# A random-feature attention loop: the third chunk's sums and divisors in one projection bank, values a step sooner, and a new order at the end of the feed-forward stage

## The chip, the core and the metric

The kernel runs as one program on one core of a Trainium2 chip. Its engines are TensorE (PE, with its weight loads as PEld), VectorE (DVE), ScalarE (ACT), GpSimd (POOL) and SyncE (SP), which here issues the DMAs. Each follows its own list of instructions in order; they meet through semaphores. The metric is the device time of one execution in microseconds (us), lower is better. TensorE's clock is granted by the chip at one of two levels, 1.2 and 2.4 GHz; the profile gives it as a share of the upper one.

## What is computed

One layer of a graph network on 1250 nodes with 1024 features and 20000 edges. Cut to what matters here:

```
xn = layernorm(x)
x  = x + relu(edge_sum(xn) @ W + b) + attention(xn)
x  = x + ffn(layernorm(x))

attention, 16 heads of 64, 256 random features:
  Q, K, V = heads(xn @ w.T)
  phi(z)  = [cos(z rf.T), sin(z rf.T)] * exp(-|z|^2 / 2) / 16
  KV = phi(K).T V,   K_sum = sum(phi(K))
  out = (phi(Q) KV) / max(phi(Q) K_sum, 1e-6),   then @ wo.T

ffn (ternary weights, activations rounded to 8 bits per row):
  down(silu(gate(x)) * up(x))
```

The output is 1250 x 1024 in fp32.

## The kernel before

Four stages follow each other: the node stage (layer norm, edge products), the attention stage (`attention_stage`, L539), the output projection (`output_stage`), and the feed-forward stage (from L1540 on). The change touches the second and the last.

**Attention** makes eight passes over `j`, one for each pair of heads; seven are one loop body, the last is written out. All of it is transposed: a projection of 128 features by 1250 nodes is cut into the chunks of `CH`, of 500, 500 and 250 nodes. The work of a pass is listed by hand, and each engine walks the same list and does its part of each piece:

- A *key phase* of steps t = 0 to 11, in which TensorE adds up the sums over keys (L1215): the sum of step s stands at t = s + 2 and waits for the split of key features into a high and a low part on VectorE (`kh` L1053, `kl` L1055). The key angles of two steps (`k_angles`, L1193) come every second step. `K_PLAN` (L638) puts pieces of the query projection between them: `("p", m, c, first, end)` is matmuls first to end of 24 (L1159) of projection m (0 query, 1 key, 2 value), chunk c.
- The *threshold products* `("t", n)` (`T_ALL`, L1128): squared norms of the queries, whose exponentials (ScalarE, L855) scale the result. Called T below; they end a key phase.
- A *query phase* of steps i = 0 to 6, listed in `Q_PLAN` (L648): query angles (L1234), the products `("out", c, m)` of query features with the sums (L1258), their division `("d", c, part)` on VectorE (L1032 to L1042), and between them the key and value projections of the next pass, its norms `("n", 1)`, its weights `("w", m)`, its values `("v", c)` and its first key angles `("k",)`. A value piece is transposed by TensorE (L1168), scaled and split by VectorE (L975 to L980).

Eight PSUM banks are in use: three `gen` for projections, thresholds and values, three `fea` for angles, two `acc` for the key sums and, after them, for numerators and divisors of the products. The `gen` banks are taken in turn: `READ` (L689) lists who reads each use last, and `free` (L1090) makes TensorE wait for the reader of three uses ago. At the start of a pass (g < 3) it waited also for the last value split, `s_vl` at j * 3 + 3 (L1100). `output` (L1241) waits, in chunks 1 and 2, until the chunk before has been divided, as they share `acc`; the first key sum of a pass waits for the last division (`s_ot`, L1211). `product_banks` (L730) says where a product goes.

ScalarE rounds the angles (L876), takes sines and cosines (L887, L888) and copies projections (L841 to L845). VectorE takes the remainders (`remainder`, L1005), the splits, and the divisions. SyncE stores a pass's result (L764) and loads weights.

**The feed-forward stage** handles ten tiles of 125 rows in steps (`tiles`, L1630): a step does the edge sums of one tile (L1930), the gate and up product of the tile before (L1963 transposes, L1973), and the down product of the one before that (L1949, L1957; result L1852, stored by L1675). In each engine's list the down part stands ahead of the gate and up part. The last two steps have no edge sums: one with both parts, one with the last down part.

Of the kernel before, what the change touches and what calls it, by code (L numbers as in the profile page):

```python
# [19 lines left out]
TR = 125  # L20
NT = N // TR
# [517 lines left out]
def attention_stage(nc, xt_scr, wq, wk, wv, rf, o_scr, wide, wo, early):  # L539

    with ExitStack() as ctx:  # L541
# [3 lines left out]
        def sem(name):  # L545
# [21 lines left out]
              for s in range(2)]  # L567
# [77 lines left out]
        T_DONE = (1, 3, 4)  # L645

        T_ALL = [("t", n) for n in range(4)]
# [16 lines left out]
                 ("p", 2, 0, 0, MM), ("p", 2, 1, 0, MM), ("p", 2, 2, 0, MM), ("v", 0), ("v", 1), ("v", 2)]  # L664

        def readers(pieces):

            found = []
            for piece in pieces:
                if piece[0] == "p" and piece[4] == MM:  # L670
                    found.append((s_vt, 3, piece[2]) if piece[1] == 2 else (s_lo[piece[1]], 3, piece[2]))
                elif piece[0] == "v":
                    found.append((s_vl, 3, piece[1]))
                elif piece[0] == "t" and piece[1] > 0:
                    found.append((s_qsc, 4, piece[1]))
# [23 lines left out]
        def angle_readers(q_plan):  # L699
# [4 lines left out]
            found += [(s_qsc, 4, 0)]  # L704
# [18 lines left out]
        def use(j, piece):  # L723

            key = {"p": lambda: (s_vt, piece[2]) if piece[1] == 2 else (s_lo[piece[1]], piece[2]),
                   "v": lambda: (s_vl, piece[1]), "t": lambda: (s_qsc, piece[1])}[piece[0]]()
# [3 lines left out]
        def product_banks(j, c):  # L730

            return gen[0:2] if is_last(j) and c == 1 else acc
# [53 lines left out]
        def _(pool):  # L786
# [19 lines left out]
            pool.sem_inc(s_qsc, 4)  # L806
# [126 lines left out]
        def _(dve):  # L933
# [86 lines left out]
            def one_pass(j):  # L1020
                last = is_last(j)

                def divided(c, part):

                    o, size = chunk(c)
                    banks = product_banks(j, c)
                    num, den, scale = banks[0][:, 0:size], banks[1][:, 0:size], ot[:, o:o + size]
                    done = j * 12 + 4 * c
                    if part == 1:
                        dve.wait_ge(s_out, j * 6 + 6 + 2 * c + 2)  # L1030
                        dve.wait_ge(s_qsc, j * 4 + 4 + T_DONE[c])
# [57 lines left out]
        def _(pe):  # L1089
            def free(j, g):  # L1090
# [5 lines left out]
                elif g < 3:  # L1096
# [3 lines left out]
                    pe.wait_ge(s_vl, j * 3 + 3)  # L1100
# [100 lines left out]
            k_angles(0, 0)  # L1201

            def one_pass(j):
                last = is_last(j)
                for t in range(NT + 2):
                    if t >= 2:
                        s = t - 2
                        if s == 0:
                            pe.wait_ge(s_v1, j * 2 + 2)
                            pe.wait_ge(s_vl, j * 3 + 3)  # L1210
                            pe.wait_ge(s_ot, j * 3 + 3)  # L1211
# [29 lines left out]
                def output(c, m):  # L1241

                    size = chunk(c)[1]
                    if m == 0:
                        if c == 0:
                            pe.wait_ge(s_kve, j + 1)
                        elif not last:
                            pe.wait_ge(s_ot, j * 3 + 3 + c)
                        elif c == 1:
# [795 lines left out]
```

## Time and profile before

| what | value |
|---|---|
| median of 3 runs | 1596.37 us (1595.91 to 1597.4) |
| the profiled execution, its own time | 1597.61 us |
| its span, first to last instruction | 1595.8 us |
| TensorE busy | 1374.4 us, 86% |
| VectorE busy | 1060.8 us, 66% |
| ScalarE busy | 715.7 us, 45% |
| mean granted TensorE clock | 0.934 |
| DMA moved | 106.86 MB |

What lies around the span is 1.8 us. Engines work side by side, so the busy times don't add up to the span. A row of the timeline gives start and duration in us, engine, line, operation, the names written and read, sizes and count; in brackets the idle time of the engine just ahead of it and what ended it. The end of a matmul is modelled and overlaps the start of the next, so the distance from start to start is what one costs in a stream.

### The profile page before, as it was taken

The page shows a single profiled execution, that of the slowest core. Times are in us where ns is not written, and L with a number is a line of the kernel's source. Part 1 is how long each engine was busy: PE and PEld are TensorE (multiplying, and loading weights), DVE is VectorE, ACT ScalarE, POOL GpSimd, SP SyncE. Part 2 cuts the span into 40 slices and gives each one's busy share as a digit, 9 for nine tenths or more (in the row PEclk, how much of TensorE's full clock was granted, in tenths as well). Part 3 has the DMA queues.
Part 4 walks back from the last instruction along what each step waited for, and adds up shares of the span by engine and source line. Part 5 has one row for each costly group of instructions (what it writes and reads, how often), then busy time and mean ns, then how long its engine had stood idle before and what let it go on. Part 6 is the DMA issues. An engine that isn't in the chain of part 4 may idle for free. (4 is left out here: it accounts for less than half of the span.)

```text
span 1595.8 us, 27252 instructions
## 1 busy us (share of the span) xinstructions
PE 1374.4 (86%) x8980; PEld 985.1 (62%) x8981; DVE 1060.8 (66%) x1842; ACT 715.7 (45%) x1112; POOL 147.6 (9%) x257
## 2 busy tenths in 40 slices
PE   1998988978989989899898998999659996799993
PEld 1776776766656666566665666666248875566662
DVE  5777776747567495684956849568765666655553
ACT  3223232245546455465554555545610006554453
POOL 4443443410000000000000000000010000000000
PEclk9999999978999999999999999999869997899997
DMA  4212114240000010000100001001154546122211
GB/s 140 87 65 101 62 70 140 94 146 27 1 29 27 13 42 0 26 29 13 43 0 26 29 10 45 0 26 69 40 167 138 161 159 235 69 84 81 63 67 52
DMA packets 50742, 106.86 MB, mean 67 GB/s; under 512 B 16562, under 2 KB 31154, under 8 KB 50324
## 3 DMA queue, kind: packets, MB, share of 16 engines
q1 hardware_dynamic: 50708, 106.43, 19.8%
q8 instruction: 18, 0.29, 0.1%
q14 instruction: 16, 0.13, 0.0%
HBM read 74.17 MB, written 32.25 MB: 67 GB/s over the span
## 5 line engine op out<-in xcount | busy, mean ns | idle before, releaser
L1159 PE MATMUL a_psg<-a_x,a_wt 128*128 128x500 f32 (+1 forms) x1728 | 386.0, 372 | 37.3 <-DVE a_vl L980 29.9
L1159 PEld LDWEIGHTS a_psg<-a_x,a_wt 128*128 128x128 f32 x1728 | 295.8, 197 | 120.3 <-issue 69.8
L876 ACT ACTIVATE a_u<-a_psf,a_cround 125x512 f32<-125x512 f32 (+2 forms) x176 | 107.1, 642 | 120.4 <-PE a_psf L1193 83.7
L409 DVE TENSOR_SCALAR n_ohs<-n_iotas,n_edget 125x1256 bf16<-125x1256 int16 x236 | 130.5, 553 | 43.9 <-issue 29.0
L1258 PE MATMUL a_psa<-a_qf,a_kv 128*64 128x500 f32 (+1 forms) x736 | 142.0, 529 | 12.1 <-ACT a_qf L888 7.9
L1010 DVE SCALAR_TENSOR_TENSOR a_r<-a_u,a_psf 125x512 f32<-125x512 f32 (+2 forms) x176 | 110.2, 626 | 61.2 <-ACT a_u L876 61.2
L887 ACT ACTIVATE a_qf<-a_r 125x512 f32<-125x512 f32 (+2 forms) x176 | 102.6, 583 | 70.6 <-DVE a_u L1013 70.0
L496 PE MATMUL n_psa<-n_ohd,n_ohs 125*128 125x75 bf16 x2320 | 105.2, 204 | 24.8 <-DVE n_ohd L412 18.8
L1505 PE MATMUL o_pso<-a_x,o_oh 128*125 128x512 f32 x480 | 118.7, 408 | 5.5 <-DVE o_oh L1423 5.5
L888 ACT ACTIVATE a_qf<-a_u,a_cquarter 125x512 f32<-125x512 f32 (+2 forms) x176 | 117.2, 666 | 0.0
L316 ACT ACTIVATE n_sums<-n_psa 125x375 f32<-125x375 f32 x100 | 43.0, 482 | 163.0 <-PE n_psa L502 153.5
L496 PEld LDWEIGHTS n_psa<-n_ohd,n_ohs 125*128 125x128 bf16 x2320 | 91.7, 102 | 33.2 <-DVE n_ohd L412 32.0
L1505 PEld LDWEIGHTS o_pso<-a_x,o_oh 128*125 128x125 f32 x480 | 91.7, 193 | 28.5 <-issue 5.6
L1258 PEld LDWEIGHTS a_psa<-a_qf,a_kv 128*64 128x64 f32 x736 | 50.2, 140 | 85.0 <-issue 65.8
L1055 DVE TENSOR_TENSOR a_kl<-a_qf,a_kh 125x1024 fp32r<-125x1024 f32 x80 | 98.0, 1225 | 2.8
L1930 PE MATMUL f_psa<-a_x 125*125 125x512 f32 x360 | 91.1, 403 | 6.0 <-DVE f_z L1844 6.0
L412 DVE SCALAR_TENSOR_TENSOR n_ohd<-n_nodes,n_edget,n_wpart 125x75 bf16<-125x75 f32 x236 | 84.5, 358 | 8.9 <-POOL n_nodes L263 8.9
L1930 PEld LDWEIGHTS f_psa<-a_x 125*125 125x125 f32 x360 | 67.6, 189 | 23.1 <-issue 6.1
L936 DVE TENSOR_TENSOR a_wt<-a_wraw,a_wt 128x1024 fp32r<-128x1024 f32 x26 | 31.6, 1219 | 70.4 <-ACT a_wt L817 70.4
L1382 POOL MEMSET o_zero<- 1x125 bf16 x1 | 0.2, 194 | 838.8 <-POOLq L541 838.8
L477 PE MATMUL n_psy<-a_x 128*125 128x512 f32 x240 | 66.1, 423 | 11.3 <-DVE a_x L431 11.3
L1013 DVE TENSOR_SCALAR a_u<-a_r 125x512 int32<-125x512 int32 (+2 forms) x176 | 70.5, 400 | 6.1
(281 smaller groups left out, 2158.2 us busy)
## 6 DMA issues: line engine op xcount, KB each, us to landing
a_x<-at_scr SPq DMA_DIRECT2D x12, 625.0 KB, 8.8
at_scr<-n_at SPq DMA_DIRECT2D x50, 125.0 KB, 2.0
n_xin<-in_x_dram SPq DMA_DIRECT2D x12, 512.0 KB, 4.4
o_x<-in_x_dram SPq DMA_DIRECT2D x12, 512.0 KB, 4.0
a_x<-x_scr SPq DMA_DIRECT2D x12, 512.0 KB, 4.2
o_of<-o_scr SPq DMA_DIRECT2D x12, 500.0 KB, 5.9
y_scr<-n_y SPq DMA_DIRECT2D x10, 512.0 KB, 2.7
a_wraw<-in_wk_dram SPq DMA_DIRECT2D x10, 512.0 KB, 3.2
```

The lines of the kernel that those rows point to most:

```text
L409: nc.vector.tensor_scalar(oh_s[par][:, h, :], iota_s[:, :], edge_t[:, 0, bass.ds(c, 1)], None, ALU.is_equal)
L412: nc.vector.scalar_tensor_tensor(out=oh_d[par][:, h, :].rearrange("p (m d) -> p m d", m=PARTS), in0=nodes[par][:, :, :], scalar=edge_t[:, ...
L496: ins = nc.tensor.matmul(ps_a[par][j // 5][:, (j % 5) * PARTS * WIN:(j % 5 + 1) * PARTS * WIN], oh_s[par][:, h, j * TR:j * TR + P], oh_d[p ...
L876: nc.scalar.activation(ub[n % 2][0:rows, 0:size], fea[unit(j, n) % 3][0:rows, 0:size], ACT.Identity, bias=c_round[0:rows, 0:1]).then_inc(s ...
L887: nc.scalar.activation(sin_out, rb[n % 2][0:rows, 0:size], ACT.Sin, scale=-TWO_PI)
L888: nc.scalar.activation(cos_out, ub[n % 2][0:rows, 0:size], ACT.Sin, bias=c_quarter[0:rows, 0:1], scale=-TWO_PI).then_inc(s_sc, 1)
L1010: nc.vector.scalar_tensor_tensor(out=r, in0=u, scalar=ROUND, in1=fea[unit(j, n) % 3][0:rows, 0:size], op0=ALU.subtract, op1=ALU.subtract). ...
L1055: nc.vector.tensor_tensor(kl[k][:, :, :], kf[k], kh[k][:, :, :].bitcast(F32), ALU.subtract).then_inc(s_kl, 1)
L1159: ins = nc.tensor.matmul(bank[:, 0:size], wt[:, m, pw, k, :], xa[:, px, k, o:o + size], start=(n == 0), stop=(n == MM - 1))
L1258: ins = nc.tensor.matmul(product_banks(j, c)[part][rows, 0:size], kv[:, h, f, DH * part:DH * part + DH], qf[:, h, f, 0:size], start=(f == ...
L1505: ins = nc.tensor.matmul(ps_o[2 * s + b], oh[s][:, po, k, :], wt[:, pw, k, b * 512:(b + 1) * 512], start=(a == 0 and k == 0), stop=(a == 2 ...
L1930: ins = nc.tensor.matmul(ps_a[m][:, :], pa[s][:, j, :], py[:, j, m * 512:(m + 1) * 512], start=(a == 0 and j == 0), stop=(a == 2 and j == ...
```

## The change

In the attention stage: the first chunk of the next query projection goes into steps 0 to 2 of the key phase in three pieces of 8 matmuls (it took steps 0 to 4), the second into steps 3 to 7, the third into steps 8 to 10; step 11 has no piece. The threshold products are three pieces, not four. The value pieces move one step forward in the query phase (also ahead of the first pass, in `START`). Numerators and divisors of the third chunk, 250 columns each, share one `gen` bank, so `("out", 2, 0)` counts as a use of a bank, and no longer waits for the division of the second chunk; the first key sum of a pass waits for the division of the second chunk only. The wait for the last value split at the start of a pass goes; the first projection waits for the second split through `READ`. At the end of the feed-forward stage, in the step with gate and up but no edge sums, every engine does the gate and up part ahead of the down part (VectorE the result after the gate's four operations), and the last tile's store is issued in four DMAs, two for each half of the columns, of 112 and 13 rows.

```
-        K_PLAN = [[("p", 0, 0, 0, 5)], [("p", 0, 0, 5, 10)], [("p", 0, 0, 10, 15)], [("p", 0, 0, 15, 20)],
-                  [("p", 0, 0, 20, MM)],
+        K_PLAN = [[("p", 0, 0, 0, 8)], [("p", 0, 0, 8, 16)], [("p", 0, 0, 16, MM)],
                   [("p", 0, 1, 0, 5)], [("p", 0, 1, 5, 10)], [("p", 0, 1, 10, 15)], [("p", 0, 1, 15, 20)],
-                  [("p", 0, 1, 20, MM)], [("p", 0, 2, 0, 12)], [("p", 0, 2, 12, MM)]]
+                  [("p", 0, 1, 20, MM)], [("p", 0, 2, 0, 8)], [("p", 0, 2, 8, 16)], [("p", 0, 2, 16, MM)], []]
-        T_COLS = [(0, 500), (500, 250), (750, 250), (1000, 250)]
+        T_COLS = [(0, 500), (500, 500), (1000, 250)]
...
-                  [("p", 2, 1, 0, 12), ("out", 1, 1), ("d", 1, 1), ("d", 1, 2), ("p", 2, 1, 12, MM)],
-                  [("d", 1, 3), ("v", 0), ("p", 2, 2, 0, MM), ("out", 2, 0), ("w", 0)],
-                  [("v", 1), ("out", 2, 1), ("d", 2, 1), ("k",), ("v", 2), ("d", 2, 2), ("d", 2, 3), ("w", 2)]]
+                  [("p", 2, 1, 0, 12), ("v", 0), ("out", 1, 1), ("d", 1, 1), ("d", 1, 2), ("p", 2, 1, 12, MM)],
+                  [("d", 1, 3), ("p", 2, 2, 0, MM), ("v", 1), ("w", 0), ("out", 2, 0)],
+                  [("v", 2), ("out", 2, 1), ("d", 2, 1), ("k",), ("d", 2, 2), ("d", 2, 3), ("w", 2)]]
...
-                 ("p", 2, 0, 0, MM), ("p", 2, 1, 0, MM), ("p", 2, 2, 0, MM), ("v", 0), ("v", 1), ("v", 2)]
+                 ("p", 2, 0, 0, MM), ("p", 2, 1, 0, MM), ("v", 0), ("p", 2, 2, 0, MM), ("v", 1), ("v", 2)]
...
+                elif piece == ("out", 2, 0):
+                    found.append((s_ot, 3, 2))
...
-            return gen[0:2] if is_last(j) and c == 1 else acc
+            if c == 2:
+                bank = gen[use(j, ("out", 2, 0)) % 3]
+                return bank[:, 0:chunk(2)[1]], bank[:, chunk(2)[1]:2 * chunk(2)[1]]
+
+            banks = gen if is_last(j) and c == 1 else acc
+            return banks[0][:, 0:chunk(c)[1]], banks[1][:, 0:chunk(c)[1]]
...
                     pe.wait_ge(sem_, j * per + n + 1)
-                    pe.wait_ge(s_vl, j * 3 + 3)
...
             k_angles(0, 0)
+            pe.wait_ge(s_vl, 2)
...
-                            pe.wait_ge(s_ot, j * 3 + 3)
+                            pe.wait_ge(s_ot, j * 3 + 2)
...
+                        elif c == 2:
+                            free(j, use(j, ("out", 2, 0)))
                         elif not last:
-                            pe.wait_ge(s_ot, j * 3 + 3 + c)
+                            pe.wait_ge(s_ot, j * 3 + 4)
...
-                if down:
+                if down and isinstance(b, int) and b == NT - 1:
+
+                    for m in range(2):
+                        sp.wait_ge(s_o, b * 2 + 1 + m)
+                        for lo, hi in ((0, 112), (112, TR)):
+                            sp.dma_start(out[b * TR + lo:b * TR + hi, m * 512:(m + 1) * 512],
+                                         o[s][lo:hi, m * 512:(m + 1) * 512]).then_inc(s_st[s], 16)
+                elif down:
                     sp.wait_ge(s_o, b * 2 + 2)
...
+                last = gate_up and not edges
...
+                if last:
+                    qt_copy()
                 if down:
                     act.wait_ge(s_hv, b * H_STEPS + 4)
...
+                if last:
+                    results()
                 if gate_up:
                     hs(nc.vector.tensor_scalar(dqh[:, 0:1], hmax[:, 0:1], wsc[0:TR, 2:3], None, ALU.mult))
...
+                if gate_up and not edges:
+                    gate_up_product()
+                    down_product()
```

## Rows read from the trace of the kernel before

**Rows 1.** Busy times in the attention passes: us, five engines, PEclk, DMA.

```profile
380.00:1120.00 740.00, 693.47 (x3781) 464.26 (x3781) 511.96 (x776) 406.88 (x692) 0.00 (x0) 0.97 0.07 23
```

**Rows 2.** The view of waits, TensorE, 370 to 1120 us: total us, times, longest us.

```profile
PE a_psg L1159 <- DVE a_vl L980: 29.9, 7, 4.5
...
PE a_psa L1215 <- DVE a_kl L1055: 4.3, 15, 0.5
```

**Rows 3.** The timeline of VectorE, from product (1,1) to the key phase's end.

```profile
657.93 0.69 DVE L1032 TENSOR_TENSOR a_psa<-a_psa,a_ot 128x500 f32<-128x500 f32 x1 [2.98 <-PE a_psa L1258]
...
665.17 0.17 DVE L970 CAST a_vh<-a_exp 125x20 fp32r<-125x20 f32 x1
...
667.55 1.22 DVE L936 TENSOR_TENSOR a_wt<-a_wraw,a_wt 128x1024 fp32r<-128x1024 f32 x1
...
679.29 1.23 DVE L1055 TENSOR_TENSOR a_kl<-a_qf,a_kh 125x1024 fp32r<-125x1024 f32 x1
...
692.12 0.67 DVE L958 TENSOR_TENSOR a_qt<-a_psg,a_qt 128x500 fp32r<-128x500 f32 x1
...
703.25 1.23 DVE L1055 TENSOR_TENSOR a_kl<-a_qf,a_kh 125x1024 fp32r<-125x1024 f32 x1
```

**Rows 4.** The timeline of TensorE, key phase of the pass before that.

```profile
579.78 0.40 PE L1215 MATMUL a_psa<-a_kh,a_vh 125*65 125x512 f32 x1
...
603.08 0.45 PE L1215 MATMUL a_psa<-a_kh,a_vh 125*65 125x512 f32 x1 [0.24 <-DVE a_kl L1055]
...
604.52 1.55 PE L1159 MATMUL a_psg<-a_x,a_wt 128*128 128x250 f32 x12
...
609.65 1.08 PE L1128 MATMUL a_psf<-a_sq,a_hones 128*128 128x500 f32 x2 [0.83 <-ACT a_sq L843]
```

**Rows 5.** The timeline of TensorE, end of that pass's query phase.

```profile
661.18 0.70 PE L1168 MATMUL a_psg<-a_ident,a_vt 128*125 128x128 f32 x4
...
665.31 1.91 PE L1258 MATMUL a_psa<-a_qf,a_kv 128*64 128x250 f32 x16 [0.60 <-DVE a_ot L1042]
...
669.61 0.96 PE L1193 MATMUL a_psf<-a_bd,a_kt 64*125 64x256 f32 x12
...
675.23 2.45 PE L1159 MATMUL a_psg<-a_x,a_wt 128*128 128x500 f32 x5 [4.23 <-DVE a_vl L980]
```

**Rows 6.** Busy times, from a pass's first projection to its first sum.

```profile
473.83:478.66 4.83, 4.83 (x22) 3.52 (x22) 4.73 (x6) 1.21 (x3) 0.00 (x0) 0.66 0.07 14
573.77:579.78 6.01, 6.00 (x23) 4.48 (x24) 5.87 (x8) 2.00 (x5) 0.00 (x0) 0.52 0.21 62
```

**Rows 7.** The timelines of TensorE and VectorE ahead of the first pass.

```profile
372.79 2.45 PE L1159 MATMUL a_psg<-a_x,a_wt 128*128 128x500 f32 x5 [4.55 <-DVE a_vl L980]
...
366.72 0.19 DVE L970 CAST a_vh<-a_exp 125x20 fp32r<-125x20 f32 x1 [17.70 <-PE a_psg L1168]
```

**Rows 8.** ScalarE's timeline and the chain that ended last, feed-forward stage's end.

```profile
1565.34 1.15 ACT L1766 ACTIVATE f_q<-f_z,f_round 125x1024 bf16<-125x1024 f32 x1 [1.62 <-DVE f_z L1890]
...
1573.69 1.02 ACT f_qt L1747
1574.75 3.68 PE f_psb L1973 x16
1578.51 0.70 ACT f_raw L1760
...
1584.70 3.69 PE f_psb L1957 x8
```

**Rows 9.** SyncE's waits, packets from 1588 us, and stores with their time to landing.

```profile
SPq L1681 <- DMA out_dram<-f_raw: 5.7, 1, 5.7
...
DMA packets 130, 0.51 MB, mean 64 GB/s; under 512 B 5, under 2 KB 5, under 8 KB 130
...
at_scr<-n_at SPq DMA_DIRECT2D x50, 125.0 KB, 2.0
...
y_scr<-n_y SPq DMA_DIRECT2D x10, 512.0 KB, 2.7
```

More of the change, by code:

```diff
@@ L637, in attention_stage @@
         MM = 3 * KD
-        K_PLAN = [[("p", 0, 0, 0, 5)], [("p", 0, 0, 5, 10)], [("p", 0, 0, 10, 15)], [("p", 0, 0, 15, 20)],
-                  [("p", 0, 0, 20, MM)],
+        K_PLAN = [[("p", 0, 0, 0, 8)], [("p", 0, 0, 8, 16)], [("p", 0, 0, 16, MM)],
                   [("p", 0, 1, 0, 5)], [("p", 0, 1, 5, 10)], [("p", 0, 1, 10, 15)], [("p", 0, 1, 15, 20)],
-                  [("p", 0, 1, 20, MM)], [("p", 0, 2, 0, 12)], [("p", 0, 2, 12, MM)]]
-        T_COLS = [(0, 500), (500, 250), (750, 250), (1000, 250)]
-        T_DONE = (1, 3, 4)
-        T_ALL = [("t", n) for n in range(4)]
+                  [("p", 0, 1, 20, MM)], [("p", 0, 2, 0, 8)], [("p", 0, 2, 8, 16)], [("p", 0, 2, 16, MM)], []]
+        T_COLS = [(0, 500), (500, 500), (1000, 250)]
+        T_DONE = (1, 2, 3)
+        T_ALL = [("t", n) for n in range(3)]
         Q_PLAN = [[("p", 1, 0, 0, 12)],
@@ L805, in _ @@
             pool.sem_inc(s_ot, 3)
-            pool.sem_inc(s_qsc, 4)
+            pool.sem_inc(s_qsc, 3)
             pool.sem_inc(s_r, NU)
@@ L1025, in divided @@
                     o, size = chunk(c)
-                    banks = product_banks(j, c)
-                    num, den, scale = banks[0][:, 0:size], banks[1][:, 0:size], ot[:, o:o + size]
+                    num, den = product_banks(j, c)
+                    scale = ot[:, o:o + size]
                     done = j * 12 + 4 * c
@@ L1257, in output @@
                                 rows = slice(DH * h, DH * h + DH)
-                                ins = nc.tensor.matmul(product_banks(j, c)[part][rows, 0:size], kv[:, h, f, DH * part:DH * part + DH],
-                                                       qf[:, h, f, 0:size], start=(f == 0), stop=(f == 3),
+                                ins = nc.tensor.matmul(product_banks(j, c)[part][rows, :],
+                                                       kv[:, h, f, DH * part:DH * part + DH], qf[:, h, f, 0:size],
+                                                       start=(f == 0 and (c < 2 or part == 0)), stop=(f == 3),
                                                        tile_position=(0, DH * h), skip_group_check=True)
+                                if c == 2 and m == 0 and f == 0 and part == 0 and h == 0:
+                                    ins.then_inc(s_gen, 1)
                     ins.then_inc(s_out, 1)
@@ L1744, in step @@
                                          ACT.Copy).then_inc(s_ht, 1)
-                if gate_up:
-                    act.wait_ge(s_qtp, b + 2)
-                    nc.scalar.activation(qt[:, :, 0:TR], ps_q[:, :].rearrange("p (k n) -> p k n", k=KD)[:, :, 0:TR],
-                                         ACT.Copy).then_inc(s_qt, 1)
+                if gate_up and not last:
+                    qt_copy()
                 if second:
@@ L1847, in step, with results @@
                             in1=bias[:, m * 512:(m + 1) * 512], op0=ALU.mult, op1=ALU.add))
-                if down:
+                def results():
                     dve.wait_ge(s_st[s], b * 8 + 16 - 8 * s)
@@ L1856, in step @@
                         dve.wait_ge(s_o, b * 2 + 2)
+                last = gate_up and not edges
+                if down and not last:
+                    results()
                 if edges:
@@ L1897, in step @@
                     operand(2)
+                if last:
+                    results()
                 if gate_up:
@@ L1944, in step, with down_product @@
                     edge_sums(s, b, 1)
-                if down:
+                def down_product():
                     pe.wait_ge(s_tern, 3)
@@ L1974, in step @@
                     ins.then_inc(s_gu, 1)
+                if gate_up and not edges:
+                    gate_up_product()
+                    down_product()
+                else:
+                    if down:
+                        down_product()
+                    if gate_up:
+                        gate_up_product()
                 if second:
```

21 lines of the change are left out of this document (12 added, 9 removed).

## The prediction

> **What bounds the kernel now.** I read the stretch of the attention passes first. There TensorE is busy 693 of 740 us at a mean granted clock of 0.97 [rows 1], so a gain must come from TensorE's idle time, or from the half-speed stretches behind it. The view of waits names that idle time: seven of the eight passes begin with the first query projection (L1159) standing 4.2 to 4.5 us for VectorE's last value split (L980), 29.9 us in all, and fifteen of the key phase's sums (L1215) wait for a key feature split (L1055), 4.3 us in all [rows 2].
>
> Next the timeline of one pass, TensorE and then VectorE. From its product (1,1) on, VectorE never stops: it idles 2.98 us until 657.93, and from there to 704.48 runs divisions, value splits, remainders and key splits back to back [rows 3]. The 4 us wait looks like the trouble, but TensorE waits again long after it: the sum at 603.08 stood 0.24 us for a key split, one sum before the phase's last [rows 4]. What TensorE loses at the phase's start it would wait for at its end. So the reader should see two chains. TensorE sets the time from the threshold product T (L1128) to the end of product (1,1); **VectorE sets it from there to the key split of step 8**; then TensorE closes the phase, 6.57 us from that sum to T, 609.65 - 603.08 [rows 4].
>
> **The loop, part by part.** I count in the pass whose VectorE rows are shown, where T comes at 711.11: 704.54 for the sum of step 8, which is VectorE's 704.48 plus the hand-over, and 6.57 behind it [rows 3, 4].
>
> *Values a step sooner.* The first value group costs VectorE 2.38 us, 665.17 to 667.55 [rows 3]. It moves to the place before product (1,1), into the 2.98 us of idle time. Its four transposes go there too: 0.46 us of TensorE (the row says 0.70, but the next operation starts 0.46 later, and its end is pipelined), which delay product (1,1) and with it VectorE by that much [rows 5]. VectorE's other work keeps its length. The first remainder of the next pass then waits some 0.2 us for the key angles, as those come only about 0.1 us earlier while VectorE is 1.9 earlier. The key split of step 0, which ended at 679.29 + 1.23 = 680.52, ends near 678.8 [rows 3]: 1.7 us gained.
>
> *The wait on the last value split goes, the third chunk leaves the sums' banks.* TensorE loses its 0.60 us before product (2,0), gets the third value group ahead of product (2,1) (0.48 us), and has the key angles done at 670.45 [rows 5]. Nothing stops the next projection: it needs the second value group, split by about 667.8, and the query weights' low part, some 1.2 us later. Two pieces of 8 matmuls and one set of angles (16 x 0.245, twice a 250-column one's 0.12 [rows 4], + 0.95: about 4.9 us) end at 675.3. **What is late next** is the first sum: it needs the key split of 678.8. So TensorE's 4.23 us of idle time are not removed; about 3.6 us of them move a few steps on.
>
> *What that does to the clock.* Behind the idle time the granted clock was at its lower level, 1.2 GHz: 4.83 us at a mean of 0.66 in one pass, 6.01 us at 0.52 in the next, for the same work [rows 6]. Lost: 4.83 x 0.34 = 1.6 us or 6.01 x 0.48 = 2.9 us. Until now TensorE caught up, as VectorE paced the phase. The passes alternate between the two; I keep four of the first and three of the second, because the idle stretch is nearly as long. Bounds: no loss, and one lasting through the phase (both rivals below).
>
> *The key phase.* TensorE needed 603.08 - 579.78 - 0.24 = 23.1 us from the sum of step 0 to that of step 8 [rows 4]. Six projection matmuls of 500 columns move ahead of it (-1.4), sixteen of 250 come in (+1.9, at 1.55 us for twelve less 0.15 of pipelined end): 23.5. VectorE needed 703.25 - 679.29 = 23.96 from split to split [rows 3]; the second chunk's query split now comes two steps sooner and so in between, +0.59 as for the first (L958, 0.67 with a pipelined end): 24.55.
>
> *The end of the phase.* Half of the third projection (1.4 us) and the 0.83 us that T stood for ScalarE's square [rows 4] came after the last sum. Now: sum of step 8 (1.44), 8 matmuls (0.95), last sum (1.4), with ScalarE's reading hidden beside it, 3.8 instead of 6.57. The threshold products have the same columns in three pieces, not four: one exponential less on ScalarE, hidden in all passes but the last (0.1 us, my estimate). If the last sum did not hide the reading, 0.83 comes back.
>
> *Sum.* By VectorE T comes at 678.9 + 24.55 + 3.8 = 707.2, 3.9 us sooner. By TensorE it comes at 678.9 + 23.5 + 1.6 + 3.8 = 707.8 or, with 2.9, at 709.1: 3.3 or 2.0 us sooner. The later of the two holds. (4 x 3.3 + 3 x 2.0) = 19.2 us for seven pass ends.
>
> *Before the first pass* the projection stands 4.55 us, and VectorE idles 17.70 us before its value work [rows 7]. The first group moves into that idle time, so the same terms hold: 3.0 us. Last pass: 0.1 us more.
>
> **The end of the feed-forward stage.** The last gate and up product no longer waits for tile 8's down product. Its input is ready at 1565.34 + 1.15 = 1566.5 [rows 8]. Transposes (about 1.0 at the low clock) and the copy, now first on ScalarE (1.02), let it start at 1568.7. It takes 3.68 us at the full clock and twice that at the low one; with the clock rising half way, it ends near 1574.6. ScalarE then has to pass tile 8's transposed copy (transposes 0.3, copy 0.6) before it reaches the gate, at 1575.5, not 1578.51. From there to the last down product it was 1584.70 - 1578.51 = 6.19 us; tile 8's two results now lie in VectorE's way, about 1.9 us where ScalarE's 0.9 were: 7.2. So 1582.7, **2.0 us sooner**; bounds 0.7 and 3.5, by where the clock rises.
>
> The last store is issued at once behind the last result, and SyncE then waits 5.7 us for it; 5 of its 130 packets are the small ones that signal its end [rows 9]. Now half of the columns leaves a result earlier, and the rest in two pieces, 224 and 26 KB. The nearest rows: 125 KB stored in 2.0 us, 512 KB in 2.7 [rows 9]. With 0.3 for the second issue I take 2.4 in all where there were 0.3 + 5.7: **3.6 us**; bounds 3.0 and 4.0.
>
> The Trainium skill, "DMA: Bandwidth & Descriptors", section "Bandwidth", speaks against this split: it advises batches of 1 MiB or more and calls transfers below 64 KB bound by their descriptors. The rows go the other way: the 512 KB store took half of what the 500 KB one did, so size is not what the last one paid for. By the rule the 3.6 us fall away.
>
> **Total** 19.2 + 3.0 + 0.1 + 2.0 + 3.6 = 27.9 us off the profiled execution's own 1597.6: 1569.7. Its time stands 1.2 above the median of 1596.4, by which it would be 1568.5. That is my forecast.
>
> **Rivals.**
> 1. *VectorE alone paces the key phase*: the idle stretch, a little shorter now, leaves the clock up or TensorE catches up. For it: TensorE's 23.5 against 24.55. Against it: every pass of before shows the low clock behind its idle time. Eight passes at 3.9, the rest as above: about 1559.5.
> 2. *The moved value group finds no cover*: product (1,1) or the group's own inputs come late, so VectorE's chain keeps its 2.38 us. For it: only 0.6 us of the idle time is left over. Against it: its input is a projection that ended a step earlier, and the exponentials are older still. Then step 0's split ends at about 681, T at 709.4 to 709.9; 1.5 us per pass, and 1578.5.
> 3. *The last store gains nothing* (the skill's rule as a mechanism: the pieces queue one behind another): 1572.
> 4. *Slower: the clock stays low behind the first sum.* Before, the low stretch fell where TensorE had slack; now every sum it slows holds the next. From a loss of 4.9 us per pass on (711.11 - 678.9 - 23.5 - 3.8), some 9.8 us at the lower level, the loop is slower; over half of the phase's work it loses 11.7, 6.8 per pass net, and 1646. Against it: the longer of the stretches shown is 6 us [rows 6].
> 5. *The loop gains nothing*: the passes are set elsewhere, in TensorE's query phase, and only part of the end's gain stays: about 1594.
>
> **How the numbers follow.** Forecast 0.56, rival 1 0.17, rival 2 0.12, rival 3 0.07, rival 4 0.04, rival 5 0.04, of which 0.03 within 0.2% (3.2 us), which is about what a measurement of this kernel can tell from no change. The forecast's own spread is 1562 to 1575 (two to five long low stretches, the bounds of the end). The range takes in rivals 1 to 3: 1559 to 1580. Faster by over 0.2%: 0.93; within: 0.03; slower: 0.04.
>
> **What would show it.** TensorE's wait at the first projection is gone, and a new one of 3 to 4 us stands before the pass's first sum, for L1055. The low clock lies behind that wait. VectorE's first value group fills the idle time before product (1,1). T follows the last sum at once. T comes two to four us sooner after the T before it. In the last stretch gate and up come first, and SyncE's last wait is near 2 us. It is wrong if the first sum does not wait, if VectorE still idles before product (1,1), or if the key phase is longer than before.

## The result, and the profile after

The changed kernel took **1574.28 us** (median of 4 runs, 1573.5 to 1577.34), the kernel before, on the same chip, 1596.14 (4 runs, 1595.77 to 1597.4). The ratio is 0.9874, 95% interval 0.9861 to 0.9887: 18 to 22 us less by that interval, 21.9 by the medians, where 27.9 were forecast. The profiled executions (own times 1597.61 and 1573.5, spans 1595.8 and 1571.0) lie 24.8 us apart in span, as the one of before took a little more than its median and the one of after a little less. Cut at the same instructions, the span gives:

| stretch | before, us | after, us | change | forecast |
|---|---|---|---|---|
| start to the attention's first transpose (code unchanged) | 327.2 | 325.5 | -1.7 | 0 |
| to the first T | 82.6 | 75.5 | -7.1 | -3.0 |
| seven passes, first T to last T | 704.2 | 693.8 | **-10.4** | **-19.2** |
| to the first output-projection product | 58.2 | 58.0 | -0.3 | -0.1 |
| to the feed-forward stage's first edge sum (unchanged) | 152.7 | 154.0 | +1.3 | 0 |
| to the end | 270.9 | 264.2 | -6.6 | -5.6 |

The end came within a microsecond of its forecast, and the seven passes gave half of theirs. The first row and the fifth show what unchanged code does from one execution to the next: 1 to 2 us.

The view of waits of TensorE in the changed kernel, 370 to 1115 us (total us, times, longest us), shows where the idle time went:

```profile
PE a_psa L1222 <- DVE a_kl L1062: 28.4, 15, 3.8
```

The wait for the last value split [rows 2] is gone, and 25.9 of its 29.9 us stand one place later: seven waits of 3.68 to 3.78 us for the key split (now L1062) ahead of a pass's first sum (now L1222). TensorE's timeline of the pass whose VectorE rows were read before shows it, from the last step of the query phase to T:

```profile
659.13 0.97 PE L1199 MATMUL a_psf<-a_bd,a_kt 64*125 64x256 f32 x12
660.03 2.09 PE L1165 MATMUL a_psg<-a_x,a_wt 128*128 128x500 f32 x8
662.06 0.97 PE L1199 MATMUL a_psf<-a_bd,a_kt 64*125 64x256 f32 x12
662.96 2.08 PE L1165 MATMUL a_psg<-a_x,a_wt 128*128 128x500 f32 x8
668.73 0.69 PE L1222 MATMUL a_psa<-a_kh,a_vh 125*65 125x512 f32 x1 [3.68 <-DVE a_kl L1062]
...
671.35 3.15 PE L1165 MATMUL a_psg<-a_x,a_wt 128*128 128x500 f32 x8
...
698.74 1.00 PE L1134 MATMUL a_psf<-a_sq,a_hones 128*128 128x500 f32 x2
```

The reader should see three things. The projection (L1165) now starts without a wait. Eight matmuls take 2.09 us ahead of the idle 3.68 us and 3.15 us behind it: the clock has fallen in between. And T stands at 698.74, 99.1 us after the T before it at 599.64. The busy times say how far the clock falls: first from the first sum to the key angles ahead of step 1's sums, then the same stretch of the next pass, then the key phase up to the sum of step 8 in those two passes, then the whole loop, and last the whole loop of the kernel before:

```profile
668.73:674.43 5.70, 5.70 (x14) 3.75 (x14) 5.56 (x8) 1.24 (x2) 0.00 (x0) 0.54 0.44 165
769.37:775.07 5.70, 5.70 (x26) 3.89 (x26) 5.56 (x8) 1.96 (x4) 0.00 (x0) 0.70 0.44 163
668.73:694.98 26.25, 25.96 (x133) 18.12 (x133) 24.26 (x35) 15.31 (x26) 0.00 (x0) 0.90 0.10 36
769.37:794.81 25.44, 25.15 (x133) 17.48 (x133) 24.26 (x35) 15.31 (x26) 0.00 (x0) 0.93 0.10 36
401.00:1094.79 693.79, 665.83 (x3586) 446.52 (x3585) 487.55 (x735) 382.51 (x650) 0.00 (x0) 0.95 0.07 25
```

```profile
409.77:1113.95 704.18, 660.32 (x3598) 441.13 (x3599) 484.25 (x736) 386.39 (x657) 0.00 (x0) 0.97 0.07 24
```

A granted 0.54 means that nearly the whole stretch ran at 1.2 GHz (the "long" low stretch below), 0.70 a shorter part of it ("short"). Six of the seven passes have the long one and 26.25 to 26.6 us from sum 0 to sum 8; one has the short one and 25.44. Over the loop the mean clock *fell*, from 0.97 to 0.95.

There is a second low stretch, in the middle of the query phase, behind the norms' 20 products of 2 columns. TensorE's timeline in a pass of the changed kernel that has it, then in the one that has it not, then in a pass of the kernel before that has it:

```profile
627.62 2.54 PE L1147 MATMUL a_psf<-a_hsel,a_sq 128*125 128x2 f32 x20
630.02 4.33 PE L1165 MATMUL a_psg<-a_x,a_wt 128*128 128x500 f32 x12
...
826.55 2.31 PE L1147 MATMUL a_psf<-a_hsel,a_sq 128*125 128x2 f32 x20
828.73 3.00 PE L1165 MATMUL a_psg<-a_x,a_wt 128*128 128x500 f32 x12
```

```profile
637.71 2.31 PE L1141 MATMUL a_psf<-a_hsel,a_sq 128*125 128x2 f32 x20
639.88 4.47 PE L1159 MATMUL a_psg<-a_x,a_wt 128*128 128x500 f32 x12
```

Norms and the products behind them: 6.7 us against 5.2, so 1.5 us a time. After the change this happens in six of the seven passes, and in one of the six, the one whose T comes at 798.57, the stretch is longer: from the start of the norms to the end of those products 7.9 us pass. Before the change it happens in three; those three are the passes of about 101.5 us, where the others took 99.95.

VectorE's timeline of the pass, from the first value split on:

```profile
644.83 0.19 DVE L977 CAST a_vh<-a_exp 125x20 fp32r<-125x20 f32 x1
...
648.26 0.69 DVE L1039 TENSOR_TENSOR a_psa<-a_psa,a_ot 128x500 f32<-128x500 f32 x1 [0.95 <-PE a_psa L1265]
...
667.45 1.23 DVE L1062 TENSOR_TENSOR a_kl<-a_qf,a_kh 125x1024 fp32r<-125x1024 f32 x1
...
675.71 0.68 DVE L965 TENSOR_TENSOR a_qt<-a_psg,a_qt 128x500 fp32r<-128x500 f32 x1 [1.20 <-ACT a_sq L850]
...
693.70 1.23 DVE L1062 TENSOR_TENSOR a_kl<-a_qf,a_kh 125x1024 fp32r<-125x1024 f32 x1
```

The first value group fills the idle time ahead of product (1,1): 0.95 us is left of 2.98 [rows 3]. But VectorE, which was to run without a pause, now stands 1.20 us for the first chunk of the query, whose last matmuls ran at the low clock: from key split to key split 693.70 - 667.45 is 26.25, not 24.55, and 1.20 of the 1.70 us more are this wait.

The chain that ended last, in the feed-forward stage's end:

```profile
1547.08 1.16 ACT f_q L1792
1548.28 1.04 PE f_psq L1996 x8
...
1550.40 5.71 PE f_psb L2006 x16
...
1563.74 3.69 PE f_psb L1989 x8
```

and the DMA view of 1560 to 1571.1 us with SyncE's last wait:

```profile
DMA packets 438, 1.02 MB, mean 92 GB/s; under 512 B 63, under 2 KB 63, under 8 KB 438
```

```profile
SPq L1699 <- DMA out_dram<-f_raw: 1.4, 1, 1.4
```

Gate and up start 2.2 us behind the input (1548.24), the last down product 15.5 us behind it; before it was 18.2 [rows 8]. The wait on the last store is 1.4 us, not 5.7 [rows 9].

### The profile page after: what moved, and what is told of

The parts are those of the page before. It is cut to its first block and busy times, and to the rows that moved or that the text cites. A ratio compares the mean times of both kernels' runs of the same rounds, so it can differ in the third digit from the quotient of the medians.

```text
span 1571.0 us, 27163 instructions
## 1 busy us (share of the span) xinstructions
PE 1376.9 (88%) x8964; PEld 987.6 (63%) x8965; DVE 1064.2 (68%) x1842; ACT 711.7 (45%) x1104; POOL 149.0 (9%) x257
## 5 line engine op out<-in xcount | busy, mean ns | idle before, releaser
L1165 PE MATMUL a_psg<-a_x,a_wt 128*128 128x500 f32 (+1 forms) x1728 | 385.4, 373 | 4.4 <-DVE a_x L993 3.3
L1165 PEld LDWEIGHTS a_psg<-a_x,a_wt 128*128 128x128 f32 x1728 | 299.5, 198 | 89.6 <-issue 35.9
L883 ACT ACTIVATE a_u<-a_psf,a_cround 125x512 f32<-125x512 f32 (+2 forms) x176 | 107.1, 641 | 99.3 <-PE a_psf L1199 63.2
L1265 PE MATMUL a_psa<-a_qf,a_kv 128*64 128x500 f32 x480 | 109.1, 597 | 2.8 <-ACT a_qf L895 2.8
L1062 DVE TENSOR_TENSOR a_kl<-a_qf,a_kh 125x1024 fp32r<-125x1024 f32 x80 | 98.0, 1225 | 2.8
L1222 PE MATMUL a_psa<-a_kh,a_vh 125*65 125x512 f32 x160 | 68.6, 429 | 28.4 <-DVE a_kl L1062 28.4
```

Of the source, the lines that this page charges most:

```text
L883: nc.scalar.activation(ub[n % 2][0:rows, 0:size], fea[unit(j, n) % 3][0:rows, 0:size], ACT.Identity, bias=c_round[0:rows, 0:1]).then_inc(s ...
L1062: nc.vector.tensor_tensor(kl[k][:, :, :], kf[k], kh[k][:, :, :].bitcast(F32), ALU.subtract).then_inc(s_kl, 1)
L1165: ins = nc.tensor.matmul(bank[:, 0:size], wt[:, m, pw, k, :], xa[:, px, k, o:o + size], start=(n == 0), stop=(n == MM - 1))
L1265: ins = nc.tensor.matmul(product_banks(j, c)[part][rows, :], kv[:, h, f, DH * part:DH * part + DH], qf[:, h, f, 0:size], start=(f == 0 and ...
```

## The experiments

The leading theory: VectorE paces the key phase at 24.55 us from sum 0 to sum 8, as the prediction worked out, and the loop misses that pace because of the low clock behind the moved idle time and at the norms. One rival: TensorE's own work became too long (the loop is bound by its instructions, not its clock). Another: the earlier values, or the dropped waits, gain nothing. Each experiment is an edit of the changed kernel, of which the main lines are shown; T to T is the length of a pass in its profile.

**1 and 2. Work added in the idle place.** The first eight projection matmuls are done twice (their first result is overwritten, so this is work added):

```
-        K_PLAN = [[("p", 0, 0, 0, 8)], [("p", 0, 0, 8, 16)], ...
+        K_PLAN = [[("p", 0, 0, 0, 8)], [("p", 0, 0, 0, 16)], ...
...
```

> The changed kernel, with the first 8 matmuls of each pass's first query projection done twice (the second time from a fresh start): 1.9 us more TensorE work per pass, all of it ahead of the first key sum, where TensorE now waits 3.7 us. Theory (the clock): that wait shrinks to about 1.8 us, the low clock behind it goes or halves, VectorE no longer waits 1.2 us for the first chunk's query split, and T to T falls from 99.2 to about 97.3 us: 1561 (1557 to 1566), faster although work was added. Rival A (VectorE's list alone sets the pass, the clock only takes slack): the wait shrinks, T to T stays, 1574 (1572 to 1576). Rival B (TensorE's amount of work sets the pass): 1.9 us more per pass, 1589.

Measured: 1557.61 us (1554.87 to 1561.52), ratio to the kernel before 0.9753 (0.9727 to 0.9779). TensorE's timeline and the busy times (the key phase to sum 8, the loop):

```profile
658.64 3.93 PE L1165 MATMUL a_psg<-a_x,a_wt 128*128 128x500 f32 x16
664.41 0.44 PE L1222 MATMUL a_psa<-a_kh,a_vh 125*65 125x512 f32 x1 [1.84 <-DVE a_kl L1062]
...
692.72 1.00 PE L1134 MATMUL a_psf<-a_sq,a_hones 128*128 128x500 f32 x2
```

```profile
664.41:688.95 24.54, 23.63 (x132) 16.61 (x132) 23.98 (x35) 15.55 (x26) 0.00 (x0) 1.00 0.11 41
405.22:1077.55 672.33, 653.04 (x3641) 439.52 (x3640) 485.67 (x735) 384.40 (x650) 0.00 (x0) 1.00 0.08 26
```

TensorE does 1.9 us more in each pass and the passes are 3 us *shorter* in the mean: 95.83, but for one of 97.33, the only one with a low stretch at its norms. Not all of the 3 us comes from the filled idle time: in passes of the same kind it is 2.0 (97.82 became 95.83 without the low stretch at the norms, 99.2 became 97.33 with it), and the rest is that stretch, in one pass instead of six. That TensorE's own work is too long is excluded (rival B of the expectation), and so is its rival A, as T to T did not stay. VectorE's 24.55 us from sum 0 to sum 8 is there to a hundredth.

Doing the eight three times,

```
-        K_PLAN = [[("p", 0, 0, 0, 8)], [("p", 0, 0, 8, 16)], ...
+        K_PLAN = [[("p", 0, 0, 0, 8)], [("p", 0, 0, 0, 8), ("p", 0, 0, 0, 16)], ...
...
```

> As the run with 8 matmuls done twice, but with those 8 done three times: 3.8 us more TensorE work per pass, which fills the wait ahead of the first key sum entirely. Theory (the clock): no wait of over 0.5 us there, no low clock in the key phase, T to T about 97.2 us, 1560 (1556 to 1565). Rival A (VectorE's list alone): 1574 (1572 to 1576). Rival B (TensorE's work): 1604.

gave 1560.88 us, ratio 0.9777 (0.9751 to 0.9803): no wait above 0.9 us, the same 28.31 us from the first sum to T, passes of 95.83 and, in the four with the low clock at the norms, about 97.35. Once the clock stays up behind the first sum, less idle time gains nothing more: VectorE sets the pace.

**3. The idle time filled with work that is due anyway.** The first chunk's projection as 12 + 12 matmuls in steps 0 and 1, every later piece a step sooner:

```
-        K_PLAN = [[("p", 0, 0, 0, 8)], [("p", 0, 0, 8, 16)], [("p", 0, 0, 16, MM)],
+        K_PLAN = [[("p", 0, 0, 0, 12)], [("p", 0, 0, 12, MM)],
...
-                  [("p", 0, 1, 20, MM)], [("p", 0, 2, 0, 8)], [("p", 0, 2, 8, 16)], [("p", 0, 2, 16, MM)], []]
+                  [("p", 0, 1, 20, MM)], [("p", 0, 2, 0, 8)], [("p", 0, 2, 8, 16)], [("p", 0, 2, 16, MM)], [], []]
```

> The changed kernel with the whole first chunk of the query projection (two pieces of 12 matmuls) ahead of the first key sum, and every later piece one step sooner; no work added. Theory (the clock): the wait ahead of the first sum shrinks from 3.7 to 1.8 us, the low clock behind it goes or halves, VectorE's wait for the first query split goes, TensorE has 1.9 us less to do between the sums, so VectorE's splits pace the phase; T comes 3.4 us behind step 8's split, not 3.8: T to T about 96.9 us, 1557 (1553 to 1563). Rival A (VectorE's list alone, clock irrelevant): only the 0.4 us at the end, 1571.

Measured: 1554.13 us, 0.972 (0.9695 to 0.9746). The longest wait is 2.0 us, the passes take 95.4 and 96.9, by the norms' clock, and one 98.5, in which norms and the products behind them take 7.9 us. That one has a short low stretch behind its first sum too (granted 0.70 over 5.7 us), but it costs nothing: from the sum to T 27.85 us pass, as in the others. Run again beside the last kernels, it gave 1548.85 us, 0.9711 (0.9698 to 0.9724), below the 1551 to 1557 expected of that run; the norms were low in two passes there, in three in the first profile.

**4. The earlier values undone.**

```
-                  [("p", 2, 1, 0, 12), ("v", 0), ("out", 1, 1), ("d", 1, 1), ("d", 1, 2), ("p", 2, 1, 12, MM)],
+                  [("p", 2, 1, 0, 12), ("out", 1, 1), ("v", 0), ("d", 1, 1), ("d", 1, 2), ("p", 2, 1, 12, MM)],
```

> The changed kernel with the first value piece moved back behind product (1,1), ahead of its division, so that its 2.4 us on VectorE lie in the chain and not in VectorE's idle time. Theory (VectorE's chain from product (1,1) to the first key split sets when the sums begin): the wait ahead of the first sum grows from 3.7 to about 5.5 us, T to T from 99.2 to about 101.2 us, 1588 (1584 to 1592). Rival (the sooner values only took away the wait for them; TensorE at its low clock sets the phase): no change, 1574 (1571 to 1577).

Measured: 1577.41 us, 0.9876 (0.9852 to 0.9901); six of the seven passes took 99.0 and one 100.6, as long in the mean (99.3) as the changed kernel's (99.1): a **miss** of the theory's total, and at first sight for the rival. VectorE's and TensorE's timelines say otherwise, with the loop's busy times behind them:

```profile
649.68 0.19 DVE L977 CAST a_vh<-a_exp 125x20 fp32r<-125x20 f32 x1 [3.61 <-PE a_psg L1174]
```

```profile
672.32 0.69 PE L1222 MATMUL a_psa<-a_kh,a_vh 125*65 125x512 f32 x1 [4.08 <-DVE a_kl L1062]
```

```profile
402.68:1097.47 694.79, 650.63 (x3586) 433.48 (x3585) 486.80 (x735) 382.63 (x650) 0.00 (x0) 0.98 0.07 25
```

VectorE idles 3.61 us, and the first sum comes 69.95 us behind T; in the one pass of the changed kernel without a low stretch at the norms it is 67.53. So 2.4 us per pass are lost, as the theory has it. But the clock came out better, 0.98 against 0.95: a low stretch at the norms in one pass only, and all seven of those behind the sum short. The two cancelled. That had to be shown with the clock held still:

**5. The same, with the idle time filled.** Experiment 3's plan, the values late as in experiment 4, and the first 12 matmuls done twice (work added) so that TensorE waits at most 0.9 us for a sum:

```
+        K_PLAN = [[("p", 0, 0, 0, 12)], [("p", 0, 0, 0, MM)],
...
+                  [("p", 2, 1, 0, 12), ("out", 1, 1), ("v", 0), ("d", 1, 1), ("d", 1, 2), ("p", 2, 1, 12, MM)],
...
```

> The kernel with the whole first chunk ahead of the sums, with the first value piece back behind product (1,1), and with the first 12 matmuls of the first chunk done twice, so that the longer wait ahead of the first sum does not grow. Theory (the sooner values are worth the 2.4 us that they take out of VectorE's chain; in the run with only this piece moved, a luckier clock hid it): T to T 97.8 us in passes without the low clock at the norms, 1571 (1567 to 1575). Rival (the place of the first value piece is worth nothing, as the run with it moved gave no difference): 1554 (1551 to 1558).

Measured: 1573.98 us, 0.986 (0.9845 to 0.9875), 25.1 us above experiment 3's 1548.85 on the same chip. T and the first sum behind it, in TensorE's timeline of experiment 3's second run and then of this kernel:

```profile
597.51 1.00 PE L1134 MATMUL a_psf<-a_sq,a_hones 128*128 128x500 f32 x2
...
666.57 0.45 PE L1222 MATMUL a_psa<-a_kh,a_vh 125*65 125x512 f32 x1 [1.86 <-DVE a_kl L1062]
```

```profile
701.15 1.00 PE L1134 MATMUL a_psf<-a_sq,a_hones 128*128 128x500 f32 x2
...
772.65 0.45 PE L1222 MATMUL a_psa<-a_kh,a_vh 125*65 125x512 f32 x1
```

The first sum comes 71.50 us behind T against 69.06, both in passes with a low stretch at the norms: 2.44 us, so the sooner values are worth 17 us in seven passes. From the first sum to T both take 27.8 us. The other 8 are in the main the norms' clock again: low in all seven passes here (99.3 us, one 100.9), in two of experiment 3's, at 1.5 us each.

**6. The dropped waits put back,** with the values still early:

```
                     pe.wait_ge(sem_, j * per + n + 1)
+                    pe.wait_ge(s_vl, j * 3 + 3)
...
-                            pe.wait_ge(s_ot, j * 3 + 2)
+                            pe.wait_ge(s_ot, j * 3 + 3)
...
                             free(j, use(j, ("out", 2, 0)))
+                            pe.wait_ge(s_ot, j * 3 + (4 if last else 5))
```

> The changed kernel with the three removed waits put back: the pass's first projection waits for the last value split, the first key sum for the last division, product (2,0) for the division of chunk 1. All places of work stay as changed. Theory (what the loop gained comes from the order of VectorE's work and from the end of the key phase, and the waits themselves were worth nothing once the values come sooner): first projection and first sum start when they did within 0.2 us, product (2,0) up to 0.6 us later inside a stretch with slack; 1574 (1572 to 1576). Rival (the shared bank and the dropped waits carry the gain): T to T back to 100.6 us, 1585.

Measured: 1574.87 us, 0.9854 (0.9831 to 0.9878), passes of 99.04 in the mean: the time of the changed kernel. Its passes are not the same, though. Product (2,0) stands 0.56 us in all seven. In TensorE's view of waits (403 to 1096 us) that is the second row:

```profile
PE a_psa L1223 <- DVE a_kl L1062: 28.7, 14, 3.8
PE a_psg L1267 <- ACT a_vt L852: 3.9, 7, 0.6
```

The view names ScalarE's last copy, but that had ended at 657.56; VectorE's division ended at 657.64 and the product began at 657.74, so it is the restored wait for the division. From T to the first sum the pass without low clock at its norms takes 68.15 us, not 67.53. Like for like the waits cost 0.6 us a pass; the clock (long behind the sum in two of the seven passes, not in six) gave it back. So the theory's total was met by luck: it took the 0.6 us to lie in slack, and they do not. The first projection's wait for the last value split does not appear at all: with the values early it is over when TensorE arrives.

**7 to 9. The end.** First the feed-forward stage's end as it was before the change, with its single store; then the new order of work with one store; then two stores, one for each half of the columns, of all 125 rows:

```
-                if down and isinstance(b, int) and b == NT - 1:
+                if False and down and isinstance(b, int) and b == NT - 1:
...
-                last = gate_up and not edges
+                last = False
...
```

> The changed attention loop with the feed-forward stage's end as before: down part ahead of gate and up in all engines, one last store. Theory: 6.6 us of the whole change lie there (the span from the edge sums' first matmul to the end), so 1581 (1579 to 1583). Rival (the stage's own variation from run to run makes most of that): 1575 to 1577.

```
-                if down and isinstance(b, int) and b == NT - 1:
+                if False and down and isinstance(b, int) and b == NT - 1:
...
```

> The changed kernel with the last tile stored by one DMA of 125 rows by 4 KB. Theory (the last store's length is what the pieces saved): SyncE's last wait 5.7 us, not 1.4, and 3.5 to 4 us more from the last result to the end. Rival (the gain at the end is that of the new order alone): no difference.

```
-                        for lo, hi in ((0, 112), (112, TR)):
+                        for lo, hi in ((0, TR),):
...
```

> The changed kernel with the last tile stored by two DMAs, one for each half of the columns, of 125 rows each (no cut at row 112). Theory (125 rows are spread over 5 of the 16 DMA engines, 112 over all 16): the second half moves 250 KB in 125 packets over 5 engines, so SyncE's last wait is about 3 to 3.7 us, between the 1.4 of four pieces and the 5.7 of one; the packets of its end count 5 for each half. Rival (only the earlier start of the first half matters): 1.4 to 2 us.

Measured: 1580.64 us, 0.9891 (0.9867 to 0.9915), for the whole end undone: 5.8 us above experiment 6's kernel, which has the new end, on the same chip, and in the profiles 271.1 us from the first edge sum on, where the changed kernel takes 264.2. The others ran once each, 1579.48 and 1579.58 us, so only their profiles are compared. SyncE's last wait, with one store and then with two halves:

```profile
SPq L1699 <- DMA out_dram<-f_raw: 5.7, 1, 5.7
```

```profile
SPq L1699 <- DMA out_dram<-f_raw: 5.5, 1, 5.5
```

and the packets of the two last stores in the version with two halves (from 1560 us on):

```profile
DMA packets 390, 1.02 MB, mean 60 GB/s; under 512 B 15, under 2 KB 15, under 8 KB 390
```

Half the bytes wait as long as all of them: a **miss**, since part of the gain was put down to the half that leaves early. What differs is the small packets that signal the end: 15 are five for each of three stores of 125 rows; the changed kernel's 63 are five for tile 8 and 29 for each half, that is, more engines for each piece. The Trainium skill, "DMA: Bandwidth & Descriptors", section "Why a DMA increments its semaphore by 16 and not by 1", says that a DMA spreads over the largest number of engines up to 16 that divides the slowest dimension of both its sides, and that each of these engines posts one increment: by that rule 5 for 125 rows, 16 for 112, 13 for 13, hence 29. The packet counts agree. So does the DMA's busy share in the changed kernel, in tenths of the 16 engines over 40 slices of 1560 to 1571.1 us: mostly 2 to 3 during tile 8's store of 125 rows, up to 9 during each half of the last tile.

```profile
DMA  0000003332233331232333210028970049960000
```

So of the 4.3 us (5.7 against 1.4) the cut into 112 and 13 rows carries 4.1, and the cut of the columns by itself 0.2. The row cut without the column cut was not run.

**10. The norms cut in two,** on top of experiment 3: ten of the 20 products, then twelve wide matmuls, then the other ten:

```
-                  [("d", 0, 3), ("n", 1), ("p", 2, 0, 0, 12), ("out", 1, 0), ...
+                  [("d", 0, 3), ("n", 1, 0, 5), ("p", 2, 0, 0, 12), ("n", 1, 5, NT), ("out", 1, 0), ...
...
```

> The kernel with the whole first chunk ahead of the sums, and besides the key norms (20 products of 2 columns, 2.3 us in a row) cut into two halves with 12 wide projection matmuls between them. Nothing is added or taken away. Theory (the narrow products in a row bring the low clock on, 1.5 us in each pass in which they do): no low stretch in the query phase, T to T 95.4 us in all passes, 2 to 6 us less than the same kernel with the norms in one piece: 1550 (1546 to 1553). Rival (the low clock there comes from elsewhere, or cutting them costs more): no change or slower, 1554 to 1557.

Measured: **1547.08 us** (1545.65 to 1547.98), 0.9697 (0.9683 to 0.971). TensorE's timeline and the loop's busy times:

```profile
659.92 0.45 PE L1223 MATMUL a_psa<-a_kh,a_vh 125*65 125x512 f32 x1 [1.86 <-DVE a_kl L1062]
...
687.77 1.00 PE L1134 MATMUL a_psf<-a_sq,a_hones 128*128 128x500 f32 x2
```

```profile
402.07:1068.66 666.59, 644.06 (x3585) 430.00 (x3584) 484.83 (x735) 384.62 (x649) 0.00 (x0) 0.99 0.08 26
```

All seven passes take 95.23 us, none has a low stretch at its norms. Beside experiment 3's two such passes of 1.5 us that is worth little here (their medians differ by 1.8, and the ranges do not overlap). That the uncut row of narrow products is what brings the low clock on is likely by this, but not shown: experiment 3 itself has it in only three and two of seven passes, experiments 1 and 4 in one, and this is one profile. It is the fastest of all kernels run: 3.0% below the kernel before, some 27 us below the changed one.

**11. The changed kernel once more.**

> The changed kernel once more, as it stands, on the same chip. Theory (its pass is about as long as the distance of the low stretches, so they fall at the same places in nearly every pass, in every execution): again a low stretch at the key norms in five to seven of the seven loop passes, and one of over 6 us behind the wait for the first sum in five to seven; 1574 (1572 to 1577). Rival (that was one execution's chance): three or four of each, 1569 to 1572.

Measured: 1573.75 us, 0.986 (0.9845 to 0.9875). T to T: 99.44, 99.23, 99.12, 99.88, 97.82, 99.18, 99.20; in the first profile 99.41, 99.23, 99.10, 99.83, 97.82, 99.20, 99.20. The loops of experiments 7 and 8, with the same code, repeat them too, within 0.06 us. Experiment 9's, also with the same code, does not: 97.68, 99.09, 99.87, 97.84, 99.20, 99.09, 100.03, with the norms low in five passes and the long stretch behind five sums. Experiment 3's two profiles differ as well, from the second pass on. So the pattern mostly repeats, in four profiles of five of this loop, but the expectation's "in every execution" does not hold, and what sets it is not shown.

## Why the prediction was right in part

**Right: where the idle time goes.** It was to leave the first projection and stand as some 3.6 us before the first sum, for the key split: 3.68 to 3.78 us. **Right: the cover for the first values**, 0.95 us left of VectorE's 2.98; experiments 4 and 5 price the move at 2.4 us a pass, the forecast's 2.38. **Right: the end of the key phase**, 3.8 us from sum 8 to T: 3.76 (698.74 - 694.98). **Right: VectorE's pace of 24.55 us**, seen wherever the clock stays up behind the first sum (experiments 1 to 3, 5 and 10). Rival 1, in which VectorE alone paces the phase, is what happens once the idle time is shorter than the change leaves it.

**Wrong: the seven passes, 19.2 us forecast, 10.4 measured.** Two steps failed. The first is "The passes alternate between the two; I keep four of the first and three of the second." The price of each was nearly right: 23.5 + 1.6 = 25.1 and 23.5 + 2.9 = 26.4 us to sum 8 were forecast, and 25.44 and 26.25 to 26.6 came. But six passes had the dear one: 3.3 + 6 x 2.0 = 15.3 us. Before, the passes took 99.95 and 101.5 us in turn but for the first, and the long low stretches came in every second one; afterwards six lengths of seven lie within 99.1 to 99.9, and six have the long stretch. The share of passes read from the old loop did not carry over to the new one.

The second was left out of the sum: the norms. The kernel before showed two lengths of pass, 1.5 us apart, and the difference was the clock behind the norms, in three of seven; the forecast took this as given. It became six of seven, and one of the six is dearer: its first sum comes 70.63 us behind T, that of the other five 69.05 to 69.17, that of the pass without 67.53. That makes 5 x 1.5 + 3.1 - 3 x 1.5 = 6.1 us more. 15.3 - 6.1 = 9.2, against 10.4 measured. Passes of the same kind account for the rest: with low norms 101.46 became 99.2, without 99.95 became 97.82, so 2.1 to 2.3 us each for a pass with the long stretch, where 2.0 was the term. The link from the clock to T is also partly another than was worked out: not only TensorE's slower work, but VectorE's 1.20 us wait on the slowed projection, which the forecast's 24.55 us for VectorE left out.

**Too small, and not decidable from one profile: the first pass,** 3.0 forecast and 7.1 measured. From the attention's first transpose to the first T, the changed start took 75.5 and 75.6 us in two profiles of the changed kernel, 78.4 in experiment 7, and between 75.0 and 80.1 over the others. One profiled execution of before stands at 82.6. The forecast's 79.6 lies inside that spread. Of the 7.1 us, 2.6 lie behind the first sum: from there to T 30.5 us became 27.9, and all other profiles but experiment 5's (26.4) have 27.6 to 28.3, so these are the change's. The other 4.5 lie ahead of it, where the runs range from 47.1 to 52.5 us and before stands at 52.1; what part of them is the change stays open. Nor do "the same terms hold" here: the first sum does not wait, and what is left of the 4.55 us [rows 7] stands at the projection and at the next key angles.

```profile
365.10 2.08 PE L1165 MATMUL a_psg<-a_x,a_wt 128*128 128x500 f32 x8 [1.04 <-DVE a_vl L987]
...
368.95 0.98 PE L1199 MATMUL a_psf<-a_bd,a_kt 64*125 64x256 f32 x12 [1.76 <-DVE a_r L1017]
```

That this stretch gave more than its term is the main reason why the total missed by less than the passes did, and as far as the forecast goes it is luck.

**Right: the end.** Gate and up were to start 2.2 us behind their input and end at 8.1: 2.2 and 7.9. The last down product was to come 2.0 us sooner (bounds 0.7 to 3.5): 2.7. The store was to take 2.4 us instead of 6.0: 1.4 of waiting, 2.8 from the last result to the end, 3.8 gained for 3.6. But the reason given was wrong in the main, so the size was met by luck: the half that leaves a result earlier gave 0.2 us of wait, the row counts of the pieces 4.1. Rival 3, and the rule that it rested on (the Trainium skill, "DMA: Bandwidth & Descriptors", section "Bandwidth": batch to 1 MiB or more), did not hold for this store: pieces of 224 and 26 KB ended sooner than one of 500.

Rival 2 is excluded by VectorE's rows, rival 4 in its full size by the low stretch's end after 5 to 6 us, and rival 5 by the shorter passes themselves.

## What to carry to other kernels

The removed wait appeared again at the next consumer of the engine that was late; the gain is what that consumer can do while it waits, so move work that is due anyway ahead of the new waiting place (experiment 3 gained as much again as the change). When a change alters a loop's length, compare passes with the same clock before crediting or blaming an edit: twice here the clock hid an edit's price completely (experiments 4 and 6). Cut the rows of a last store so that more engines share it, as 112 and 13 rows did here for 125; its size mattered far less.

## What the runs showed of the hardware that was not expected

- **Added TensorE work made the kernel faster:** 1.9 us more in each pass, and passes of the same kind 2.0 us shorter, as the idle time before the first sum fell from 3.7 to 1.8 us; the clock over the loop rose from 0.95 to 1.00.
- **A busy TensorE can lose its clock.** Twenty back-to-back products of 2 columns, 2.3 us and no idle time in the trace, were followed by a granted clock at the 1.2 GHz level in six of seven passes of the changed kernel, and in three and two of seven in experiment 3's two profiles; there, cut into two tens with twelve products of 500 columns between, in none of seven.
- **Which passes run slow often repeats from run to run,** to 0.06 us in four profiles of the changed loop, and in a fifth it does not. A small edit can change it: experiment 6 lengthened passes of the same kind by 0.6 us and had the long stretch in two passes instead of six, with no change of the total.
- **A store of 125 rows waited 5.7 us at 500 KB and 5.5 us at 250 KB;** cut at row 112 it waited 1.4.
